# Recurrent layer with gated FFN: one of the four deferred scan bodies moved into the input-product loop

## The diff under test

Body 4 is emitted behind the front of chunk 6, in the loop over the input products, instead of being the first of the deferred ones. Three bodies (5 to 7) stay deferred. In the first pass, which has no FFN, the rest of the bodies follow the loop directly.

```diff
                 V(lambda a=ui, b=xi2: nc.vector.tensor_tensor(
                     a, a, b, ALU.subtract))
-                if 2 <= m <= 5:
+                if 2 <= m <= 6:
                     emit_rest(m - 2)
             if not has_prev:
-                for mm2 in range(4, CH):
+                for mm2 in range(5, CH):
                     emit_rest(mm2)
...
                 if sub == 0 and has_cur:
-                    for mm2 in range(4, CH):
+                    for mm2 in range(5, CH):
                         emit_rest_deferred(mm2)
                     rest_last_prev = list(rest_last)
                     chain_done = VE.n
```

## The computation

```python
xn = _layernorm(x, axis=-1)
# s: linear recurrence with complex diagonal Lambda
Lambda = jnp.exp(-jnp.exp(nu_log) + 1j * jnp.exp(theta_log))
Bu = jnp.einsum('ph,blh->blp', B_norm, xn)
_, xs = jax.lax.associative_scan(apply_step, (Ls, Bu), axis=1)
s = jnp.einsum('hp,blp->blh', Cmat, xs).real + D * xn
# g: FFN
h = jax.nn.relu(jnp.einsum('bsh,hi->bsi', xn, W1) + b1)
g = _silu(jnp.einsum('bsi,ih->bsh', h, W2) + b2)
return x + s * g
```

## Baseline

| | before |
|---|---|
| time, median of 3 runs | 3852.42 us |
| the profiled execution's own time | 3849.6 us |
| its span, slowest core | 3848.5 us |
| PE busy | 3024.5 us (79%) |
| DVE busy | 2196.7 us (57%) |
| ACT busy | 1112.9 us (29%) |
| share of the chain that ended last: PE, DVE, DMA | 47%, 28%, 14% |
| mean granted TensorE clock, slowest core | 0.892 |

### Its profile

The page is one execution under the profiler, slowest core; times in us unless marked ns, Lnnn a source line. Parts: engine busy times, 40 slices in busy tenths (PEclk is TensorE's granted clock), DMA queues, the critical chain, the costliest instruction groups (busy, mean ns, idle before and its releaser), DMA issues.

```text
span 3848.5 us, 62623 instructions; the slowest of 8 cores (3808.3 to 3848.5 us)
## 1 busy us (share of the span) xinstructions
PE 3024.5 (79%) x21760; PEld 2213.8 (58%) x21760; DVE 2196.7 (57%) x4122; ACT 1112.9 (29%) x2022; POOL 22.1 (1%) x46
## 2 busy tenths in 40 slices
PE   2401497897979897897979897997879897997998
PEld 1200256484856657583847666583747566584867
DVE  5680057464746757464747657474747657574601
ACT  3201232322322232322323232423323232323322
POOL 0010000000000000000000000000000000000000
PEclk9855598898989899998989898998989898998999
DMA  5776458383856658393956668493957667493866
GB/s 137 180 168 141 139 193 267 134 284 130 287 194 213 226 181 279 134 296 118 293 189 230 208 202 258 153 292 111 304 170 239 199 219 252 157 294 117 287 230 219
DMA packets 409237, 800.99 MB, mean 208 GB/s; under 512 B 50528, under 2 KB 50528, under 8 KB 406880
## 3 DMA queue, kind: packets, MB, share of 16 engines
q1 hardware_dynamic: 361184, 738.26, 58.6%
q10 hardware_dynamic: 41984, 41.95, 3.1%
q0 software_dynamic: 5760, 16.78, 2.8%
HBM read 755.01 MB, written 58.72 MB: 211 GB/s over the span
## 4 chain that ended last, share of the span: by engine, by line
PE 47%; DVE 28%; DMA 14%; issue 6%; ACT 3%; DVEq 1%; ACTq 0%; SPq 0%; POOL 0%; POOLq 0%
PE PB L564 12%; PE PB L786 10%; PE PB L696 6%; PE PA L829 6%; PE PA L696 5%; PE PB L829 5%; DMA wslot<-sc_b 4%; DMA wslot<-sc_w 4%; DVE s_b L860 3%; DMA h<-W 3%; DVE cS L209 3%; DVE sS L212 3%; DVE tmp L205 2%; DVE tmp L207 2%; DVE g_b L874 2%
## 5 line engine op out<-in xcount | busy, mean ns | idle before, releaser
L786 PE MATMUL PB<-xnf,wslot 128*128 128x256 bf16 x8192 | 931.7, 278 | 37.8 <-DMA wslot<-sc_w 37.8
L786 PEld LDWEIGHTS PB<-xnf,wslot 128*128 128x128 bf16 x8192 | 816.2, 100 | 152.7 <-issue 42.1
L796 ACT ACTIVATE h<-PB,b_tab 128x256 bf16<-128x256 f32 x1024 | 484.6, 473 | 580.1 <-PE PB L786 550.5
L829 PE MATMUL PA<-h,wslot 128*128 128x256 bf16 x4096 | 468.0, 272 | 44.5 <-ACT h L796 44.5
L829 PE MATMUL PB<-h,wslot 128*128 128x256 bf16 x4096 | 468.1, 273 | 0.0
L829 PEld LDWEIGHTS PA<-h,wslot 128*128 128x128 bf16 x4096 | 398.5, 98 | 98.3 <-issue 52.5
L829 PEld LDWEIGHTS PB<-h,wslot 128*128 128x128 bf16 x4096 | 400.7, 98 | 46.4
L860 DVE SCALAR_TENSOR_TENSOR s_b<-xnf,d_tab,s_b 128x256 f32<-128x256 bf16 x256 | 124.1, 485 | 436.2 <-ACT g_b L843 410.6
L696 PE MATMUL PB<-xnf,wslot 128*128 128x512 bf16 x1024 | 257.3, 415 | 81.5 <-DMA wslot<-sc_b 81.5
L426 PE MATMUL PB<-ident,s_b 128*128 128x128 f32 x256 | 62.1, 423 | 310.5 <-ACT s_b L418 215.9
L719 DVE TENSOR_TENSOR xsre<-vv,cS 128x512 bf16<-128x512 bf16 x128 | 88.6, 692 | 366.3 <-ACT vv L707 354.3
(11 more groups left out here) (89 smaller groups left out, 2892.7 us busy)
## 6 DMA issues: line engine op xcount, KB each, us to landing
wslot<-sc_w SPq DMA_DIRECT2D x256, 2048.0 KB, 10.8
wslot<-sc_b SPq DMA_DIRECT2D x32, 2048.0 KB, 10.4
wslot<-sc_c SPq DMA_DIRECT2D x32, 2048.0 KB, 10.8
xsl<-x SPq DMA_DIRECT2D x32, 1024.0 KB, 6.0
out<-xsl ACTq DMA_DIRECT2D x32, 1024.0 KB, 4.5
h<-W POOLq DMA_DIRECT2D x8, 1024.0 KB, 13.8
sc_w<-h SPq DMA_DIRECT2D x8, 1024.0 KB, 8.3
h<-W POOLq DMA_DIRECT2D x32, 256.0 KB, 4.2
```

Of the source, the lines that this page charges most:

```text
L786: inst = nc.tensor.matmul(bank[:, 0:256], pslot(jw)[:, kk * 1024 + ml * 128: kk * 1024 + (ml + 1) * 128], xnf_p[:, kk * NSUP + sub * NSUB: ...
L796: ev = S(lambda m2=mi, b=bank: nc.scalar.activation(h1[:, m2 * NSUB:(m2 + 1) * NSUB], b[:, 0:256], AF.Relu, bias=b1_tab[:, m2:m2 + 1]))
L829: inst = nc.tensor.matmul(w2bank[m], pslot(jw)[:, kl * 1024 + m * 128: kl * 1024 + (m + 1) * 128], h1[:, (q * 8 + kl) * NSUB: (q * 8 + kl ...
```

## Timing with the edit

Faster: a run takes 2.6% less time than it did.

The kernel after takes 3753.56 us (median of 9 runs), beside 3852.82 us (median of 10 runs) for the kernel before. The ratio is 0.974 with a 95% interval of 0.9726 to 0.9753. That is 95 to 106 us of 3852.82 us; runs of after lie between 3745.34 and 3753.56 us, those of before between 3842.43 and 3853.22 us. (In some runs the cores of a die show a lower granted clock and take longer: the medians of 9 and 10 include them, every ratio, range and mean leaves them out.)

What follows compares the result with a forecast made beforehand. VectorE's queue holding up TensorE's second-half transposes was taken as the bound; 14 steps x 7.53 us = 105 us, 3852 - 105 = 3747 us, nothing added for faster restarts, range 3718 to 3777 us.

Steps and rivals of the forecast that it cites:

- The main cause: Second token half: VectorE's queue of four bodies, table rotation and half layer norm holds TensorE's transposes up, 14.49 us.
- The size, 105 us: VectorE's queue in 14 steps with a rotation: one body of 7.53 us less in each, 105 us in all.
- The next gate: Second half's transposes: wait falls to 6.96 us, above the first half's 1.67 us, so nothing else should end last.
- The free place: Behind the seventh front part, before the first half's L860: VectorE idles 16.12 us; the body costs nothing, 8.59 us left.
- The rival in the prediction: First half: moved body, stretched by traffic, uses up the idle time; 203 us more, 3950 us; chance of slower 0.03.

## Review

### Why the prediction was right

**The main cause.** VectorE held TensorE up in the second half of 14 of the 16 passes that finish a block: it was still working off a fixed queue (four scan bodies, the rotation of the tables, half a layer norm) when the Silu output was ready. Taking 7.53 us out of that queue in 14 passes took 104.9 us from TensorE's wait for the gated tile (227.5 to 122.6 us) and the time fell from 3852.82 to 3753.56 us. With the queue filled up again by scratch work of the same length, and the body still early, the kernel took 3853.18 us; with 8.40 us of table rotation taken from the queue in the body's stead it took 3738.9 us. So what decided is the length of the queue; that the body was done early gave nothing by itself (the refilled kernel against the one before: ratio 1.0004, 0.9993 to 1.0015).

**The size, 105 us.** The prediction multiplied one body's 7.53 us by 14 passes, got 105 us and so 3747 us. The wait shrank by 104.9 us on the slowest cores of the two profiles. The time, which is that of the slowest core, fell by 95 to 106 us by the ratio, 99 us by the medians. The few microseconds between are a matter of which core ends last: the mean span of the 8 cores fell by 104.9 us (3831.1 to 3726.2 us), as the product says, but the slowest core ended 15.7 us above that mean in the kernel before and 22.1 us above it after. In the profile of the kernel after, the four cores that end last waited 36.5 to 42.7 us for W1 weights (L786), the other four 22.9 to 30.3 us; why the cores differ stays open.

**The next gate.** The prediction said that the shortened wait, some 7 us, would still lie above the first half's 1.67 us, so that nothing else would end last. That held: the wait of the pass read became 6.16 us where 6.96 us were forecast, and after the change L860 still starts directly behind the queue, 5.3 us after its Silu input is there. The limit is near, though: with a second body moved as well the kernel takes 3710.89 us, about 38 us less where the first body gave about 100, and in the second half VectorE waits for the Silu output (2.72 us in the pass read).

**The free place.** The prediction called the early place free because VectorE stood idle there for 16.12 us and 8.59 us would be left. Free it was (first half's wait 64.7 us before and 65.1 us after), and the sum was about right: over the 15 passes with such a place the idle time is 7.44 to 12.56 us after the change, 8.71 us in the median. But not all of that idle time is room. The multiply L860 is not the first to wait for the early part: ScalarE does not start its table load and the four Silu tiles before VectorE's last early instruction. The kernel is the reason: a body uses the first 512 columns of `g_b` as its second scratch tile (L100), Silu writes its output to `g_b`, and so ScalarE is made to wait for the last early body (L815). In the pass read after the change VectorE's last early instruction ended at 1831.00 us, the table load began at 1839.28 and L860 only at 1843.57 us:

```profile
1830.58 0.42 DVE L728 TENSOR_TENSOR vv<-vv,xsim 128x512 bf16<-128x512 bf16 x1
```

So of the 12.56 us of idle time 8.28 us can be used before the load is late; in the tightest of the 15 passes, with 7.44 us of idle time, it is 3.80 us. A second body of 7.53 us ran into it: with it moved early as well, the load waited for VectorE in 8 passes of the slowest core, and the first half's wait rose from 65.1 to 74.5 us there, and to 96.2 us in the mean of the 8 cores. Whether a scratch tile of its own for the bodies would free the rest of the place was not tested.

**In-order queues.** VectorE took L860 up only behind the queue although its input was there: in the kernel before the fourth Silu tile ended at 1736.96 us and L860 began at 1750.59 us, 0.10 us after the layer norm's last instruction ended.

```profile
1736.49 0.47 ACT L843 ACTIVATE g_b<-PA,b_tab 128x256 f32<-128x256 f32 x1 [0.40 <-PE PA L829]
```
```profile
1750.32 0.17 DVE L230 TENSOR_SCALAR carry<-tmp 128x2 f32<-128x2 f32 x1
```

The Trainium skill, on the page "Perfetto Trace Analysis" in the section on the Tensor Engine instruction, says that the queues of VectorE and ScalarE are strictly first in, first out; the traces agree, with those 13.6 us.

**The rival in the prediction.** It feared that the moved body would use up the first half's idle time, and gave 3950 us. It did not come true with the one body; with a second one moved early it began, with 9.4 us more wait in the first half on the slowest core and 31 us in the mean of the 8 cores, far from 203 us.

### What to carry to other kernels

An in-order engine that is busy 57% of the time can still be what everyone waits for: read which work stands in its queue between two deadlines, and move work across the deadline, whatever work it is, into a stretch where the engine idles. The worth of a move was the length of the moved work times the number of passes (105 us forecast and 104.9 us measured in the mean of the cores), up to the point where the queue no longer ends last; the next gate's time (here the Silu output) tells in advance how much of a second move will count. When you measure how much fits into an idle stretch, take the end from the earliest instruction on any engine that waits for this work, not from the engine's own next instruction. And compare the mean of the cores beside the slowest one: the second body was worth 38 us by the slowest core and 30 us by the mean.

### What the runs showed of the hardware

Halving TensorE's pause gave little of its clock back. The granted clock by stretch, in the kernel before (the end of W2, the pause, the transposes, the first state products; the columns are us, busy time of PE, PEld, which is TensorE's weight load, DVE, ACT and POOL, then PEclk, the granted clock as a share of 2.4 GHz, DMA share, GB/s):

```profile
1730.00:1739.70 9.70, 9.70 (x91) 8.55 (x88) 7.69 (x20) 3.32 (x7) 0.00 (x0) 1.00 0.95 322
1739.80:1754.30 14.50, 0.03 (x1) 0.01 (x1) 11.85 (x25) 0.47 (x1) 0.00 (x0) 0.58 0.52 173
1754.30:1760.10 5.80, 3.69 (x17) 3.27 (x18) 4.74 (x8) 0.00 (x0) 0.00 (x0) 0.50 0.00 1
1760.10:1766.50 6.40, 6.40 (x25) 2.67 (x24) 1.67 (x5) 3.34 (x4) 0.00 (x0) 0.80 0.44 168
```

and in the kernel after, the last three of these stretches:

```profile
1699.80:1705.90 6.10, 0.00 (x1) 0.00 (x0) 5.08 (x10) 0.47 (x1) 0.00 (x0) 0.94 0.94 267
1705.90:1711.70 5.80, 3.65 (x16) 3.27 (x17) 4.70 (x8) 0.00 (x0) 0.00 (x0) 0.50 0.47 183
1711.70:1718.70 7.00, 7.00 (x26) 2.83 (x24) 1.70 (x5) 3.90 (x4) 0.00 (x0) 0.73 0.46 162
```

In both the engine comes out of its pause at 0.50, which is 1.2 GHz, and eight transposes take 1.94 us, where the first eight of the first half take 1.07 us behind a wait of 1.67 us (at 1890.88 us in the kernel before). After the pause of 6.16 us the first eight state products took 3.62 us and in the same pass of the kernel before 3.17 us; over the 13 passes whose row shows all eight they took 3.17 to 3.62 us before and 2.39 to 3.62 us after. With two bodies moved the pause was 1.03 us, and the first eight transposes behind it took 1.07 us. But the fall came all the same, only later: the transposes left the engine busy for 2.53 of 5.50 us, and the first eight state products took 3.36 us at a granted clock of 0.82:

```profile
1689.50:1695.00 5.50, 2.53 (x17) 2.03 (x18) 4.53 (x7) 0.00 (x0) 0.00 (x0) 0.92 0.97 279
1695.00:1702.00 7.00, 7.00 (x28) 2.92 (x27) 1.87 (x5) 3.68 (x4) 0.00 (x0) 0.82 0.71 276
```
```profile
1689.48 1.07 PE L891 MATMUL PB<-ident,g_b 128*128 128x128 f32 x8 [1.03 <-DVE g_b L874]
1693.51 1.32 PE L891 MATMUL PB<-ident,g_b 128*128 128x128 f32 x8 [2.97 <-DVE g_b L874]
1694.62 3.36 PE L564 MATMUL PB<-xsre,wslot 128*128 128x512 bf16 x8
```

The Trainium skill, on the page "TensorE: Matmul & The Clock Gate" in its part on the clock gate, gives 1.2 GHz for an idle engine and 2.4 GHz for a busy one; the traces agree, with 0.50 in the transposes after the longer pauses and 1.00 during W2. The mean granted clock of the slowest core rose from 0.892 to 0.903; the pause itself accounts for part of that, with 14.50 us at 0.58 before and 6.10 us at 0.94 after. TensorE's busy time for the same work, as a mean of the 8 cores, only fell from 3020.3 to 3015.2 us.
